# One graph attention layer with residual and layernorm on 8192 nodes: fewer crossbar transposes, three negative PSUM banks, x loaded at once, and some work put in another order

## The diff under test

- x: all 16 row groups of x (256 KB each) are loaded one after the other into the space of the values, instead of through a ring of four; slab 0 is loaded behind the tenth, slabs 1 to 3 behind the last.
- Slabs 4 to 23 are loaded by SP's queue; before, ACT issued these loads.
- The maximum over all partitions is made by two small PE transposes and a DVE reduction, in place of a GpSimd instruction. GpSimd makes the first products ahead of its branch, for slab 1 (before: from slab 2 on), and the values of slab 0 are made ahead of the branch.
- In group 0, the low values and the split of a slab come behind the compare and the packs of later slabs.
- From pair 16 on, every fourth pair is transposed by PE into PSUM bank psT0, the others by the crossbar. So three row blocks have a negative bank of their own, and the fourth (r = 3) goes back to two matmuls of 129 columns.
- ACT takes out the sums of the group before ahead of its compare of slab 3, not behind it.
- The last four slabs (before: two) are multiplied row block by row block, each behind its own wait.

```diff
-    SPLIT_BLOCKS = RB
+    SPLIT_BLOCKS = 3
+    TAIL = PB
+    X_FIRST = 10
+    SP_LOADS = 20
-        WIDE_Q = range(2, VQ - 2)
+        WIDE_Q = range(1, VQ - 2)
         def by_dma(e):
-            return e >= FIRST_DMA
+            return e >= FIRST_DMA and e % 4 != 3
+        def bank(e):
+            return (pe_turns(e) - 1) % TB if e < FIRST_DMA else 0
-        neg_acc = [psT[r][:, :] for r in range(SPLIT_BLOCKS)]
+        neg_acc = [psT[1 + r][:, :] for r in range(SPLIT_BLOCKS)]
...
             for g in range(NG):
-                if g >= XR:
-                    sp.wait_ge(xt_ready, g - XR + 1)
-                sp.dma_start(x_nat[g % XR], x_rows[:, g * RB:(g + 1) * RB, :]).then_inc(x_landed[g % XR], 16)
-                if g % XR == XR - 1:
-                    load_slab(sp, g // XR)
+                if g == X_FIRST:
+                    load_slab(sp, 0)
+                sp.dma_start(x_nat[g], x_rows[:, g * RB:(g + 1) * RB, :]).then_inc(x_landed[g], 16)
+            for n in range(1, RING):
+                load_slab(sp, n)
...
+                for n in range(SP_LOADS):
+                    sp.wait_ge(mask_ready, n + 1)
+                    load_slab(sp, n + RING)
...
-            pool.wait_ge(pmax_in, 3)
-            nc.gpsimd.partition_all_reduce(stat[:, 3:6], stat[:, 0:3], P, RMAX).then_inc(pmax_out, 1)
...
+            pool.wait_ge(qs_ready, 4)
+            products_of(WIDE_Q[0])
...
-                if n + RING < NG * SLABS:
+                if SP_LOADS <= n < NG * SLABS - RING:
                     act.wait_ge(mask_ready, n + 1)
                     load_slab(act, n + RING)
...
-                    compare(g, m, g * SLABS + m)
                     if m == 3 and not first:
                         evacuate(g - 1)
                         load_res(g - 1)
+                    compare(g, m, g * SLABS + m)
...
-                    if first:
-                        low_values(m)
-                    split(g, n)
+                    if not first:
+                        split(g, n)
                     if m + 1 < SLABS:
                         compare(g, (m + 1) * SC, m + 1)
...
                         pack(i)
+                    if first:
+                        if m:
+                            low_values(m)
+                        split(g, n)
                     rest(g, n)
...
-                pe.wait_ge(neg_ready, NG * SLABS)
-                for r in range(RB):
-                    for m in range(SLABS - AHEAD, SLABS):
+                for r in range(RB):
+                    for m in range(SLABS - TAIL, SLABS):
+                        if r == 0:
+                            pe.wait_ge(neg_ready, g * SLABS + m + 1)
...
+            pe.wait_ge(pmax_in, 3)
+            nc.tensor.transpose(p_stat, stat[:, 0:3], ident[:, :]).then_inc(tops_turned, 1)
+            pe.wait_ge(tops_found, 1)
+            nc.tensor.transpose(p_tops, tops[:, 0:1].broadcast_to([3, P]), ident[0:3, 0:3]).then_inc(pmax_out, 1)
```

More of the change, by code:

```diff
@@ L13 @@
 AX = mybir.AxisListType
-RMAX = bass.bass_isa.ReduceOp.max
 P = 128
@@ L55, in gat_kernel @@
     CW = D + 2
-    XR = 4
+    X_FIRST = 10
+    SP_LOADS = 20
     VQ = NC // SC
@@ L119, in gat_kernel @@
         s_line = nc.dram_tensor("s_line", (NC, P), F32)
-        x_sign = sb("x_sign", [P, XR * GROUP], F32)
-        assert IB * SLAB <= 4 * XR * GROUP
-        x_nat = [x_sign[:, k * GROUP:(k + 1) * GROUP].rearrange("p (r d) -> p r d", r=RB) for k in range(XR)]
+        assert N <= NC * 2 * C1
+        x_nat = [v_words[:, k * GROUP:(k + 1) * GROUP].rearrange("p (r d) -> p r d", r=RB) for k in range(NG)]
+        x_sign = sb("x_sign", [P, IB * W4], F32)
         above = [x_sign[:, :].bitcast(U8)[:, k * SLAB:(k + 1) * SLAB] for k in range(IB)]
@@ L135, in gat_kernel @@
         gmax = sb("gmax", [P, NG], F32)
+        tops = sb("tops", [3, 1], F32)
         ident_h = sb("ident_h", [P, P], F16)
@@ L178, in by_dma @@
         def by_dma(e):
-            return e >= FIRST_DMA
+            return e >= FIRST_DMA and e % 4 != 3
         def pe_turns(e):
-            return e + 1
+            return e + 1 if e < FIRST_DMA else FIRST_DMA + (e - FIRST_DMA) // 4 + 1
         def dma_turns(e):
-            k = e - FIRST_DMA
+            k = (e - FIRST_DMA) // 4 * 3 + (e - FIRST_DMA) % 4
             return k % DB, k // DB + 1
@@ L191, in turned_mask @@
                 return swung_words[dma_turns(e)[0]].rearrange("p (c w) -> p c w", c=SC)
-            return turned_words[(pe_turns(e) - 1) % TB]
+            return turned_words[bank(e)]
         def wait_turned(eng, e):
@@ L207, in pack_slot_used_by, with swung_last @@
             return e - KL if e >= FIRST_LONG + KL else -1
+        def swung_last(e):
+            return max(d for d in range(e) if by_dma(d) and dma_turns(d)[0] == dma_turns(e)[0])
+        def bank(e):
+            return (pe_turns(e) - 1) % TB if e < FIRST_DMA else 0
         def turned_last(e):
-            return max(d for d in range(e) if not by_dma(d) and pe_turns(d) == pe_turns(e) - TB)
+            return max(d for d in range(e) if not by_dma(d) and bank(d) == bank(e))
         def pairs_ahead_of(p):
@@ L226, in gat_kernel @@
         p_lines = acc[0][0:NC, 0:P]
+        p_stat = acc[1][0:3, 0:P]
+        p_tops = acc[2][:, 0:3]
         p_mean = psT[3][:, 0:D]
@@ L231, in gat_kernel @@
         w_in_landed = sem("w_in_landed")
-        x_landed = [sem(f"x_landed{k}") for k in range(XR)]
+        x_landed = [sem(f"x_landed{k}") for k in range(NG)]
         slab_landed = [sem(f"slab_landed{k}") for k in range(RING)]
@@ L254, in gat_kernel @@
         pmax_in = sem("pmax_in")
+        tops_turned = sem("tops_turned")
+        tops_found = sem("tops_found")
         pmax_out = sem("pmax_out")
@@ L341, in _ @@
                         if uses > 1:
-                            sp.wait_ge(neg_ready, 2 * (e - DB) + 2)
+                            sp.wait_ge(neg_ready, 2 * swung_last(e) + 2)
                         sp.wait_ge(pack_ready, 2 * e + 2)
@@ L383, in products_of @@
                                             ).then_inc(prod_ready, 1)
+            pool.wait_ge(qs_ready, 4)
+            products_of(WIDE_Q[0])
             with pool.If(path_of(pool) == 1):
[L386 to L389, removed]
+                for m in WIDE_Q[1:]:
+                    pool.wait_ge(low_parts, m - 1)
                     products_of(m)
@@ L523, in high_values @@
                         ins.then_inc(high_act, 1)
+            act.wait_ge(xt_ready, NG)
+            high_values(0)
             def compare(g, m, n):
@@ L535, in _ @@
             act.wait_ge(srow_copied, 1)
-            act.wait_ge(xt_ready, NG)
             act.wait_ge(steep_ready, 1)
@@ L574, in group @@
                 for m in range(SLABS):
-                    if first:
+                    if first and m:
                         high_values(m)
-                        if m == 0:
-                            factors()
+                    elif first:
+                        factors()
                     if m == 9 and not first:
@@ L626, in _ @@
             with act.If(path_of(act) == 1):
-                load_next(0)
                 group(0, True)
@@ L675, in largest_wh @@
                                         apply_absolute_value=True).then_inc(gmax_ready, 1)
-            keep_wh(0)
-            for g in range(1, NG):
+            for g in range(NG):
                 keep_wh(g)
-                largest_wh(g - 1)
-            largest_wh(NG - 1)
+                largest_wh(g)
             nc.vector.tensor_reduce(stat[:, 0:1], wh[:, :, D], AX.X, ALU.max).then_inc(pmax_in, 1)
@@ L687, in _ @@
             link(nc.vector.tensor_scalar(neg_t[:, :], wh[:, :, D], -1.0, None, ALU.mult))
+            dve.wait_ge(tops_turned, 1)
+            nc.vector.tensor_reduce(tops[:, :], p_stat, AX.X, ALU.max).then_inc(tops_found, 1)
             dve.wait_ge(pmax_out, 1)
+            link(nc.vector.tensor_copy(stat[:, 3:6], p_tops))
             nc.vector.tensor_scalar(stat[:, T_NEG], stat[:, T_MAX], -1.0, None, ALU.mult).then_inc(bias_ready, 1)
@@ L1002, in _ @@
             compare(0, 0, 0)
+            low_values(0)
             path = path_of(dve)
@@ L1012, in _ @@
                 dve.wait_ge(srow_landed, 16)
+                dve.wait_ge(low_parts, 1)
+                dve.wait_ge(prod_ready, 2)
                 take_mean()
@@ L1030, in turn_x @@
             def turn_x(g):
-                pe.wait_ge(x_landed[g % XR], 16 * (g // XR + 1))
+                pe.wait_ge(x_landed[g], 16)
                 if g >= 2:
@@ L1035, in turn_x @@
                 for r in range(RB):
-                    ins = nc.tensor.transpose(p_xt[g % 2][:, r * P:(r + 1) * P], x_nat[g % XR][:, r, :], ident[:, :])
+                    ins = nc.tensor.transpose(p_xt[g % 2][:, r * P:(r + 1) * P], x_nat[g][:, r, :], ident[:, :])
                 ins.then_inc(xt_ready, 1)
@@ L1080, in _ @@
             EARLY_SUMS = NC // 2
+            SUMS_AHEAD = 4
```

(11 more changed lines are left out.)

## The computation

```python
Wh = x @ W
e = (Wh @ a[:128, 0])[:, None] + (Wh @ a[128:, 0])[None, :]
e = jnp.where(e > 0, e, 0.2 * e)
e = jnp.where(adj > 0, e, -9e15)
h = jax.nn.softmax(e, axis=1) @ Wh
y = x + jax.nn.elu(h)
out = (y - mean(y)) / sqrt(var(y) + 1e-5)      # over the last axis
```

## Baseline

| what | value |
|---|---|
| time, median of 3 runs | 1032.48 us (1031.09 to 1038.91) |
| profiled execution: time, span | 1036.56 us, 1034.6 us |
| busy share PE, DVE, ACT, POOL | 94%, 90%, 86%, 20% |
| HBM read | 280.82 MB |
| PE busy in 0 to 50 us | 36.02 us, granted clock 0.94 |
| PE busy in 50 to 100 us | 44.61 us, DVE 49.66 us |
| PE busy in 112 to 175 us | 53.12 us, ACT 60.12 us, DVE 52.54 us, granted clock 0.92 |
| PE busy in 420 to 600 us | 175.81 us, DVE 167.33 us, ACT 161.85 us, granted clock 0.99 |
| DVE, last rest (line 782) | ends at 1011.7 us |
| first row block of the last group, its sums taken out (ACT L607) | 1018.01 us |
| last work of DVE (L958) | starts at 1031.53 us |

### Its profile

One profiled execution on the slowest core, in us unless ns is written; L12 is line 12 of the kernel. 1 busy time (PEld: TensorE's weight loads), 2 busy tenths in 40 slices (PEclk: granted clock), 3 DMA queues, 4 the chain that ended last, 5 costly groups with the idle time before them and its releaser, 6 DMA issues.

```text
span 1034.6 us, 24022 instructions
## 1 busy us (share of the span) xinstructions
PE 975.3 (94%) x9096; PEld 855.2 (83%) x9096; DVE 932.6 (90%) x2383; ACT 890.7 (86%) x1044; POOL 203.4 (20%) x209
## 2 busy tenths in 40 slices
PE   7798878999999999999999999999999999999995
PEld 7687778988887888788888888888888888878884
DVE  3799978799998989899898989999898989899895
ACT  4798989889898998889898998989898988889851
POOL 0054112031121203121121203121121203112121
PEclk9999998999999999999999999999999999999998
DMA  8686699999999999999999999999999999999910
GB/s 265 250 293 203 212 308 367 295 298 350 294 281 321 303 320 333 274 301 350 312 314 307 323 311 312 327 315 329 287 341 295 334 308 322 304 293 340 310 33 18
DMA packets 226341, 301.34 MB, mean 291 GB/s; under 512 B 70256, under 2 KB 95024, under 8 KB 226096
## 3 DMA queue, kind: packets, MB, share of 16 engines
q10 hardware_dynamic: 153872, 272.47, 85.1%
q1 hardware_dynamic: 72352, 27.31, 11.9%
HBM read 280.82 MB, written 4.23 MB: 276 GB/s over the span
## 4 chain that ended last, share of the span: by engine, by line
PE 42%; DMA 18%; ACT 14%; DVE 13%; issue 7%; ACTq 4%; POOL 1%; SPq 0%; DVEq 0%; POOLq 0%
PE acc L1104 20%; PE psT L1107 18%; DMA slabs<-in_adj_dram 17%; ACT x_sign L530 6%; ACT mask L489 6%; ACTq L316 4%; DVE x_sign L761 4%; PE acc L1110 3%; DVE shared L774 2%; DMA x_sign<-in_x_dram 1%; DVE shared L782 1%; DVE shared L752 1%; DVE values L712 1%; PE acc L1046 1%; PE psT L1036 1%
## 5 line engine op out<-in xcount | busy, mean ns | idle before, releaser
L1104 PE MATMUL acc<-values,shared 128*128 128x258 f16 x3840 | 863.5, 273 | 18.3 <-DVE scratch L796 15.6
L1107 PE MATMUL psT<-values,shared 128*128 128x258 f16 x3584 | 800.8, 274 | 0.0
L489 ACT ACTIVATE mask<-slabs 128x2048 uint8<-128x2048 int32 x256 | 487.6, 1906 | 73.5 <-DVE shared L755 44.3
L1104 PEld LDWEIGHTS acc<-values,shared 128*128 128x128 fp8e4 x3840 | 378.0, 98 | 72.0 <-issue 21.3
L1107 PEld LDWEIGHTS psT<-values,shared 128*128 128x128 fp8e4 x3584 | 344.0, 96 | 53.4
L530 ACT ACTIVATE x_sign<-s_row,steep_t 128x512 uint8<-128x512 f32 x512 | 338.5, 710 | 8.3 <-DVE shared L774 6.6
L761 DVE TENSOR_SCALAR x_sign<-s_row,neg_t 128x512 uint8<-128x512 f32 x512 | 256.9, 543 | 0.0
L782 DVE SCALAR_TENSOR_TENSOR shared<-shared 128x256 int32<-128x256 int32 x448 | 205.4, 499 | 0.0
L774 DVE SCALAR_TENSOR_TENSOR shared<-shared,x_sign 128x256 int32<-128x256 int32 x448 | 181.1, 445 | 4.1 <-PE acc L1110 1.8
L416 POOL TENSOR_TENSOR scratch<-mean_wh,empty 128x512 f32<-128x512 f32 x15 | 18.5, 1230 | 410.5 <-DVE rden L812 410.5
L755 DVE SCALAR_TENSOR_TENSOR shared<-mask,shared 128x256 int32<-128x256 int32 x118 | 70.4, 597 | 4.0
(11 more groups left out here) (116 smaller groups left out, 540.5 us busy)
## 6 DMA issues: line engine op xcount, KB each, us to landing
slabs<-in_adj_dram ACTq DMA_DIRECT2D x504, 512.0 KB, 8.9
x_sign<-in_x_dram SPq DMA_DIRECT2D x16, 256.0 KB, 4.9
slabs<-in_adj_dram SPq DMA_DIRECT2D x8, 512.0 KB, 6.1
scratch<-in_x_dram ACTq DMA_DIRECT2D x16, 256.0 KB, 8.7
s_row<-s_line SPq DMA_DIRECT2D x1, 3840.0 KB, 12.8
out_dram<-scratch ACTq DMA_DIRECT2D x15, 256.0 KB, 11.9
shared<-shared SPq DMA_TRANSPOSE x112, 8.5
out_dram<-scratch SPq DMA_DIRECT2D x4, 64.0 KB, 1.6
```

The lines of the kernel that those rows point to most:

```text
L489: nc.scalar.activation(mask[n % MB], slab[n % RING], ACT.Sign).then_inc(mask_ready, 1)
L1104: ins = mm(acc[r][:, 0:2 * C1], pos[:, at:at + P], values_of[:, 0:2, :], start=start, stop=stop and apart, skip_group_check=True)
L1107: return mm(neg_acc[r][:, 0:2 * C1], neg[:, at:at + P], values_of[:, 2:4, :], start=start, stop=stop, skip_group_check=True)
```

## A guess before measuring

The prediction took PE to bound the kernel from group 2 on; its terms summed as 1032.5 - 12 + 5.4 + 6.3 - 5 - 1 - 5 - 2 = 1019, taken as 1020 us, range 1009 to 1031 us.

## Timing with the edit

New time over old: 0.9766, so faster.

The kernel after takes 1009.28 us (median of 4 runs, 1008.76 to 1009.74), the kernel before took 1031.78 us beside it: the ratio is 0.9766, 95% interval 0.9735 to 0.9797, so 22.5 us less. The profiled execution of the kernel before was itself 4.8 us above that median (1036.56 us), so the two traces differ by 28.0 us of span and not by 22.5.

The account below looks back on a forecast made before the run.

Parts of the forecast that it names:

- cheaper values of slab 1: At the start, in group 0: slab 1's values were to save 1 us.
- The 12 us at the group starts: Group starts from group 2 on: taking the sums out one compare earlier removes most of PE's 15.6 us wait, 12 us less.
- fewer transposes on the crossbar: Pairs moved from crossbar to PE: the crossbar's work is hardly on the path, so its relief gives nothing directly.
- The rival that the forecast named: Group starts: ACT waits for PE instead, the 12 us stay, PE work adds 12 us: 1038 us; slower by over 1% 0.05.
- The added work of PE: 14 groups: 896 pairs of masks in the slower form, 5.4 us more, and 112 transposes by PE, 6.3 us more.
- The loads by SP: From 112 to 175 us, where PE idles for 10 us with ACT full: without ACT's load issues 5 us less.
- x at once: At the start: no x loads waiting for a ring place, PE's own work sets the pace, about 6 us less.
- the tail: At the end: four slabs by row blocks, first block out 5 us earlier, the end set by the last, 2 us less.
- the maximum by PE: At the start: the maximum by way of PE gives 1 us back of the 6 us saved on x.

## Looking back

### Why the prediction was right about the direction and wrong about the size

**The main cause.** The largest part of the gain came from group 0, where a new order keeps the DVE compares clear of GpSimd's products. With the old order of group 0 put back in the kernel after (low values and split ahead of compare and packs, products released by the split) it took 1019.52 us for 1009.28, so 10.2 us more, of the 22.5 us gained. In its trace 7.0 us of that lie in group 0 and 2.0 us ahead of it; another 1.8 us, in group 1, are a stretch of low clock that kernels with the new order show as well (below). So the order is worth some 8 us. DVE sets the pace of slabs 2 to 12 (in the kernel before it was busy for 49.66 of the 50 us from 50 to 100), and the two compares of a slab took 2.34 us while GpSimd multiplied, 1.56 us when only one of them met a product, 0.87 us with GpSimd idle. Two slabs took 10.7 us (compares at 64.2 and 74.9 us) with the old order, 9.2 us (66.5 and 75.7 us) with the new one: 0.78 us a slab, which is just what the pair of compares lost. With DVE's new order kept and only GpSimd's release put back the kernel took 1011.76 us, and the compares 1.68 us, so it is the place of the compare that counts.

**The step that failed: group 0.** The forecast took 1 us off this stretch, for cheaper values of slab 1. It had no term for the new order of DVE's work, which put it at nothing. The trace had group 0 fall from 85.7 to 76.6 us. The page of before held the hint: the compares lasted 543 ns on average over the kernel, and their median was 480 ns; at 70 us they took 1160 and 1265 ns. The forecast never asked why one instruction of a fixed shape had two lengths.

**The 12 us at the group starts.** The forecast said that PE waited 15.6 us for sums that ACT takes out late, that taking them out one compare earlier would save 12 us, and that fewer transposes on the crossbar would give nothing. The waits did go, all 15.6 us, but the sharing out was wrong. With the taking out late again the kernel took 1012.02 us and PE waited for only 0.9 us; with the crossbar and the four banks as before and the early taking out it took 1004.15 us and waited 4.3 us; with both as before 1014.26 us and 10.3 us. Two remedies cover the same wait, and the second to come is worth little. Beside a crossbar as before, the earlier taking out was worth 10.1 us by the medians (1014.26 against 1004.15) and 7.4 us by the traces, not far from the 12 of the forecast. How the second remedy works is not shown. A lighter crossbar brings slabs in earlier (median landing 6.2 us for 9.0 with this alone put back), and ACT's waits for slabs fell from 26.3 to 2.0 us. But the same edit gives PE 11.3 us more work, 0.8 us a group, and a PE that comes to the group's start later waits less whatever the crossbar does: with the taking out late it waited 9.4 us less, and groups 2 to 15 were no shorter, 810.7 us for 808.7. No run has the one without the other. The rival that the forecast named, ACT waiting for PE at the group starts, came too (34.7 us in 53 waits), but PE did not wait for it.

**The added work of PE.** The forecast was 11.7 us, 5.4 for the block that goes back to 129 columns and 6.3 for the 112 transposes. With both taken back, groups 2 to 15 took 802.2 us with 4.3 us of waits, so 797.9 us of work, against 809.2 us: 11.3 us. This term was right. It also means that this part of the change costs more than it brings: without it the kernel took 1004.15 us, 5.1 us less.

**The clock after a wait.** Groups 2 to 15 fell by 8.3 us in the traces. The waits that went (15.6 us) less the work that came (11.3 us) make 4.3 us; 4.0 us are left. In the kernel before, two of the waits at group starts were followed by a lower granted clock. The first of them, in windows (columns: window, its length, busy time of PE, PEld, DVE, ACT and GpSimd with their instructions, then the granted clock, DMA share and GB/s):

```profile
435.00:439.00 4.00, 1.75 (x17) 1.31 (x15) 0.86 (x3) 4.00 (x10) 0.00 (x0) 1.00 1.07 211
...
440.00:444.00 4.00, 4.00 (x24) 2.88 (x23) 3.93 (x12) 3.13 (x4) 0.00 (x0) 0.59 1.05 384
444.00:448.00 4.00, 4.00 (x39) 3.48 (x37) 3.93 (x13) 4.00 (x4) 0.66 (x1) 1.00 1.09 363
```

PE idled for 2.25 of 4 us, and a microsecond later 4 us held 24 matmuls and not 39: for most of them it ran at 1.2 GHz and not 2.4 (starts 0.21 to 0.22 us apart for 0.11). At a clock of 0.59 for 4 us some 1.6 us are lost. Around the wait at about 906 us the granted clock was 0.75 from 905 to 910 us and 0.91 from 910 to 915 us, another 1.7 us. Together that is an estimate of 3.3 of the 4.0 us. The Trainium skill, "TensorE: Matmul & The Clock Gate", in its Part 1, says that the clock is set according to how busy PE has recently been; these two falls, each behind a wait of 2.2 us, fit that. The other nine waits were followed by none, and the forecast had no term for it.

**The clock in group 1.** The kernel after ran from 120 to 124 us at full clock, where the kernel before had 0.57 (136 to 140 us) and all six kernels with something put back 0.57 to 0.63. That is 1.6 to 1.7 us of the 2.1 us by which group 1 got shorter. In a kernel that had the same waits of PE ahead of this stretch to 0.02 us the clock fell all the same, so no part of the change can be given the credit.

**The loads by SP.** The forecast was 5 us, since PE idled for 10 us between 112 and 175 us while ACT was full. With ACT issuing them again the kernel took 2.8 us more. More than half of PE's idle time there was not ACT's: two waits for packs of DVE, 5.6 us, stand unchanged in the kernel after. Of the 2.8 us, 1.8 us lie in group 1 in the trace and are the low clock of above, so what the loads themselves are worth is some 1 us, ahead of the first product (44.1 us for 43.1), and no more than the noise.

**x at once and the tail.** Both terms came out near the forecast. The last projection of x is done 5.1 us earlier for a forecast of 6 us; the first product came 6.3 us earlier for a forecast of 6 us (6 less 1 for the maximum by PE, and 1 for slab 1's values). The end behind the last product fell by 2.2 us for a forecast of 2 us; the first row block came out 19.9 us ahead of the end and not 16.6, so 3.3 us earlier against the end and not the 5 us forecast. Neither was tried alone.

**The sum.** Forecast by stretch: start, group 0 and group 1 together 11 us less, groups 2 to 15 0.3 us less, the end 2 us less. The traces had 17.5, 8.3 and 2.2 us, 28.0 us together; the medians differ by 22.5 us, and in which stretch the profiled execution of the kernel before lost its 4.8 us above the median is not known. Group 0 (8 us too little) and the waits with the clock behind them (8 us too little) are the misses; the loads, at 5 us for some 1, erred the other way.

### What to carry to other kernels

When one instruction of one shape has two lengths in the timeline, look at what the other engines do under the long ones; moving either by a microsecond can be worth more than taking an instruction out. When two remedies are put in for the same wait, price each with the other already in place: the one that costs work (here 11.3 us of PE) may buy nothing any more. A wait of the pacing engine costs more than its length where its clock falls behind it: two waits of 2.2 us cost some 1.7 us each on top. And before 2 us are put down to an edit, the granted clock of both traces should be laid side by side: here a stretch at half clock, which one kernel was spared, would otherwise be counted into the worth of every edit that was put back.

### What the runs showed of the hardware

A DVE compare (tensor_scalar, 512 f32 elements from SBUF) takes 0.48 us with GpSimd idle and 1.16 to 1.27 us when a GpSimd tensor_tensor of 516 elements (1.05 us) runs beside it; split and rest, which take one operand from PSUM, ran under the same products in 0.41 us each, their usual time. It isn't a matter of size: in the kernel after, where a pair of products begins at 33.75 us, two small instructions of DVE (64 elements) take about a product's length each. They took 0.27 and 0.18 us in the kernel before, where GpSimd was idle. The one between them, of a single element, took its usual 0.15 us beside the second product, so not every tensor_scalar waits.

```profile
33.75 2.05 POOL L392 TENSOR_TENSOR values<-shared,q 128x516 f32<-128x516 f32 x2 [31.65 <-DVE q L716]
33.77 1.09 DVE L738 TENSOR_SCALAR z<-shared,stat 128x64 f32<-128x64 f32 x1
34.90 0.15 DVE L742 TENSOR_SCALAR stat<-stat 128x1 f32<-128x1 f32 x1
34.97 0.88 DVE L743 TENSOR_SCALAR zmin<-z 128x64 f32<-128x64 f32 x1
```

And a pack with both operands in SBUF took 1.32 us, not 0.43, in the kernel with GpSimd's release put back, where a product began 0.01 us ahead of it:

```profile
38.22 2.23 POOL L392 TENSOR_TENSOR values<-shared,q 128x516 f32<-128x516 f32 x2 [1.34 <-DVE narrow L749]
38.23 1.32 DVE L769 SCALAR_TENSOR_TENSOR packed<-mask,packed 128x256 int32<-128x256 int32 x1
```

It goes the other way too: at 40.55 us in the kernel after a product that began 0.16 us behind a compare took 1.95 us, where the median of the 26 products is 1.05 us.

The Trainium skill, "SBUF — State Buffer", section "Who interferes with whom", says that DVE and GpSimd share one pair of SBUF ports, that whoever comes first keeps it for a whole instruction while the other stands still, that tensor_scalar can need the pair, and that an instruction with two SBUF inputs meets GpSimd's reads. The traces fit all of it: the 64-element instructions take a product's length, the pack with two inputs in SBUF 1.32 us, the operations with one input in PSUM their usual 0.41 us, and a product behind a compare is the longer one. No kernel without GpSimd's products was run, so the lock is read from these lengths and not from a run that takes it away.
